# A graph network's edge sort: waits between the compare steps of five late stages on VectorE

## The chip, the cores and the metric

One NeuronCore of a Trainium2 chip runs the whole program. The metric is device time in microseconds (us), the median of three runs; one further execution was recorded by the hardware profiler, and all rows of the trace come from that one.

## The reference

Two rounds of a message-passing layer on a graph of 12500 nodes with 64 features and 400000 edges. The inputs are normalized first; each round gathers node rows by edge, sums the messages by `row`, and updates the nodes with a GRU cell:

```python
h = jnp.maximum(_layernorm(x, axis=-1), 0.0)
for t in range(2):
    src, dest = x[row], x[col]                    # x starts as h
    messages = jnp.concatenate([dest, src, edge_attr], 1) @ msg_W[t].T + msg_b[t]
    agg = jax.ops.segment_sum(messages, row, num_segments=12500)
    x = _gru_cell(agg, x, ...)
return x_in + x
```

The edges come ordered by `dst`; the sums go by `src` (`row`).

## The kernel before

The kernel regroups the edges by source node. C = 104 partitions hold 3847 edges each (padded to SORTED = 3848), and each partition sorts its own run. An edge is two 32-bit words, `v = 0` and `v = 1`, which are sorted as two independent arrays, so every compare step is four VectorE instructions: for each `v` a minimum (L1004) into the lower place and a maximum (L1005) into the higher one. Each of the four adds one to the semaphore `passed[v]`. Elements that a stage leaves alone are copied by ScalarE (L907, semaphore `carried[v]`). VectorE waits, ahead of a stage's first operation on `v`, for all `passed[v]` and `carried[v]` of the stage before; the two arrays alternate, so such a wait is normally over by the time it is reached.

The last nine stages are done twice: first on the lower half of each run (4 x 481 places), then on the upper half. With `UPPER_AT` as the number of the first step on the upper half and `LAST_STEP` = `UPPER_AT` + 8 as the first step of the final stage, the upper half's steps have 450, 706, 834, 898, 930, 946, 954 and 958 elements per instruction, and a final stage of two steps has 481 and 480.

What the sort feeds, in the same block of code:

- SyncE's queue (L766, L768) writes the sorted lower half to two places in HBM, `lower_dram` and `sorted_dram`, 1.6 MB each, when the lower half is done. It writes the upper half to `sorted_dram` (L770, 1.6 MB) when the upper half is done.
- GpSimd issues 49 indirect DMAs (L793), one for each pair of 128-node tiles. Each reads 104 start offsets `start_i[0:C, m]` out of SBUF and gathers 104 rows of 1040 bytes into `taken`. The first 22 (groups 0 and 1 of five, with 12 and 10 gathers) read `lower_dram` and wait for its write alone; the other 27 (groups 2, 3 and 4, with 12, 8 and 7) wait for both writes of `sorted_dram`. They are issued in one fixed order.
- VectorE's `decode(g)` (L1040 to L1057) waits for all gathers of group g, TensorE transposes the result (L816, L825), ScalarE copies it out (L922, L932), and VectorE's `split_attr` (L1064 to L1067) finishes a group. `decode(0)` comes behind the whole sort in VectorE's order. Operations inside `decode` and `split_attr` are chained: each one waits for the semaphore of the one ahead.
- Then the block ends, and the two rounds of message sums follow, which take the rest of the span, with TensorE, VectorE and ScalarE all busy.

Of the kernel before, what the change touches and what calls it, by code (L numbers as in the profile page):

```python
# [58 lines left out]
def wait(engine, sem, value):  # L59

    if not isinstance(value, int) or value > 0:
        engine.wait_ge(sem, value)  # L62
# [68 lines left out]
def build(nc, x, src, dst, attr, msg_W, msg_b, Wih, bih, Whh, bhh, out):  # L131
# [53 lines left out]
    with ExitStack() as ctx:  # L185
# [12 lines left out]
        def sem(name):  # L198
            return ctx.enter_context(nc.semaphore(name))
# [319 lines left out]
        UPPER_AT = LOWER_AT + sum(len(stage) for stage in LAST_STAGES[SPLIT_STAGE:])  # L519
        LAST_STEP = UPPER_AT + sum(len(stage) for stage in LAST_STAGES[SPLIT_STAGE:-1])  # L520
# [18 lines left out]
        passed = [sem(f"passed{v}") for v in range(2)]  # L539
# [104 lines left out]
        late_rooms = [late[:, v, :] for v in range(2)]  # L644
        WIDE = [n for ops, _ in stages() for n, width, _ in ops if width >= 880]
        PER_JOB = 13
        SUMS = 4
        MEAN = SUMS - (-NT // PER_JOB)
        SQUARES = MEAN + 2
        VAR = SQUARES - (-NT // PER_JOB)  # L650
        ROOT = VAR + 2
        NORMS = ROOT + 3
        HIGH = NORMS - (-NT // 8)
        LOW = HIGH + 4
        BUSY = [*range(SUMS, MEAN), *range(SQUARES, VAR), HIGH, HIGH + 1, LOW, LOW + 1]
        COUNTING = [job for job in range(MEAN, len(WIDE)) if job not in BUSY][:NB - EARLY]
# [11 lines left out]
        def some(job, n):  # L668
            return range(min(job * n, NT), min(job * n + n, NT))
# [50 lines left out]
        with nc.Block() as block:  # L720
# [108 lines left out]
            def _(act):  # L829
                def stray_job(n):  # L830
                    if n == 0:
                        act.wait_ge(limits_ready, 2)
                        act.wait_ge(lane_ready, 1)
                        act.wait_ge(counts_ready, EARLY)
                        nc.scalar.activation(beyond[:], lane_i, ACT.Relu, bias=limits[:, 0:1],
                                             accum_out=stray[:, 0:1]).then_inc(stray_ready, 1)
                    elif n == 1:
                        act.wait_ge(stray_ready, 1)
                        nc.scalar.activation(beyond[:], lane_i, ACT.Relu, scale=-1.0,
                                             accum_out=stray[:, 1:2]).then_inc(stray_ready, 1)  # L840
                    elif n == 2:
                        act.wait_ge(stray_ready, 2)
                        nc.scalar.activation(beyond[:], attr_in, ACT.Relu, bias=limits[:, 1:2],
                                             accum_out=stray[:, 2:3]).then_inc(stray_ready, 1)
                    else:
                        act.wait_ge(stray_ready, 3)
                        nc.scalar.activation(beyond[:], attr_in, ACT.Relu, bias=limits[:, 1:2], scale=-1.0,
                                             accum_out=stray[:, 3:4]).then_inc(stray_ready, 1)

                def row_sums(tiles):  # L850
                    act.wait_ge(rows_in, 32)
                    for t in tiles:
                        nc.scalar.activation(spread_out[:, t, :], h[:, t, 0:H], ACT.Copy, accum_out=total[:, t:t + 1]).then_inc(sums_done, 1)

                def square_sums(tiles):
                    act.wait_ge(sums_done, NT)
                    act.wait_ge(norms_ready, 1)
                    for t in tiles:
                        nc.scalar.activation(spread_out[:, t, :], h[:, t, 0:H], ACT.Square, bias=less_mean[:, t:t + 1],
                                             accum_out=squares[:, t:t + 1]).then_inc(sums_done, 1)  # L860
# [7 lines left out]
                def job_of(job):  # L868

                    half = slice(0, NT // 2) if job in (HIGH, LOW) else slice(NT // 2, NT)  # L870
                    if job < SUMS:
                        stray_job(job)
                    elif job < MEAN:
                        row_sums(some(job - SUMS, PER_JOB))
                    elif SQUARES <= job < VAR:
                        square_sums(some(job - SQUARES, PER_JOB))
                    elif job in (HIGH, HIGH + 1):
# [60 lines left out]
            def _(dve):  # L938
# [22 lines left out]
                for ops, moves in stages():  # L961
                    if ops[0][0] == FIRST_STEPS - 1:
                        dve.wait_ge(stray_ready, 4)
                        dve.wait_ge(low_ready, 2)
                    if ops[0][0] == UPPER_AT - 2:
                        dve.wait_ge(counts_ready, NB)
                        nc.vector.tensor_scalar(own_start[:, 0:1], lane_no[:], float(2 * LOWER), None, ALU.mult).then_inc(starting, 1)
                        nc.vector.tensor_scalar(own_start[:, 1:2], lane_no[:], float(2 * SORTED), None, ALU.mult).then_inc(starting, 1)
                        nc.vector.tensor_scalar(below_words[:], balance[:], -1.0, float(EW), ALU.mult, ALU.add).then_inc(starting, 1)
                        dve.wait_ge(starting, 3)  # L970
                        nc.vector.tensor_scalar(start_i[:, EARLY_PAIRS:NB], below_words[:, EARLY_PAIRS:NB], own_start[:, 1:2], None,
                                                ALU.add).then_inc(starting, 1)
                        nc.vector.tensor_scalar(capped[:], below_words[:, 0:EARLY_PAIRS], float(CAP), None, ALU.min).then_inc(starting, 1)
                        dve.wait_ge(starting, 5)
                        nc.vector.tensor_scalar(start_i[:, 0:EARLY_PAIRS], capped[:], own_start[:, 0:1], None,
                                                ALU.add).then_inc(starting, 1)
                    if ops[0][0] == LAST_STEP:
                        for v in range(2):
                            dve.wait_ge(passed[v], 2 * steps_done)
                            dve.wait_ge(carried[v], moves_done[v])  # L980
                    for n, _, places in ops:
                        if n == WIDE[MEAN + 1]:
                            dve.wait_ge(sums_done, NT)
                            nc.vector.tensor_scalar(less_mean[:], total[:], -1.0 / H, None, ALU.mult).then_inc(norms_ready, 1)
                        elif n == WIDE[VAR + 1]:
                            dve.wait_ge(sums_done, 2 * NT)
                            nc.vector.tensor_scalar(var[:], squares[:], 1.0 / H, EPS, ALU.mult, ALU.add).then_inc(norms_ready, 1)
                        elif n == WIDE[ROOT + 2]:
                            dve.wait_ge(sums_done, 2 * NT + 1)
                            dve.wait_ge(norms_ready, 2)  # L990
                            step(nc.vector.reciprocal(newton[:], std[:]))
                            step(nc.vector.tensor_tensor(newton[:], newton[:], var[:], ALU.mult))
                            step(nc.vector.tensor_tensor(newton[:], newton[:], std[:], ALU.add))
                            step(nc.vector.tensor_scalar(newton[:], newton[:], 0.5, None, ALU.mult))
                            step(nc.vector.reciprocal(rstd[:], newton[:]))
                            nc.vector.tensor_tensor(shift[:], less_mean[:], rstd[:], ALU.mult).then_inc(norms_ready, 1)
                        elif n == WIDE[HIGH + 3]:
                            dve.wait_ge(sums_done, 3 * NT + 3)
                            dve.wait_ge(stray_ready, 4)
                            nc.vector.tensor_tensor(rest, h[:, :, 0:H], parts[:, :, 0:H], ALU.subtract).then_inc(norms_ready, 1)  # L1000
                        for v, (low, high, low_to, high_to) in enumerate(places):
                            wait(dve, carried[v], moves_done[v])
                            wait(dve, passed[v], 2 * steps_done)
                            nc.vector.tensor_tensor(low_to, low, high, ALU.min).then_inc(passed[v], 1)  # L1004
                            nc.vector.tensor_tensor(high_to, low, high, ALU.max).then_inc(passed[v], 1)  # L1005
                    steps_done += len(ops)
                    moves_done = [done + len(some_moves) for done, some_moves in zip(moves_done, moves)]
# [872 lines left out]
```

## Time and profile before

| | us |
|---|---|
| median of three runs (lowest, highest) | 2292.99 (2291.53, 2293.34) |
| the profiled execution, its own time | 2290.76 |
| its span in the trace | 2288.8 |
| VectorE busy | 2132.3 (93%) |
| ScalarE busy | 1894.5 (83%) |
| TensorE busy | 1507.7 (66%) |
| GpSimd busy | 743.5 (32%) |

The share of an engine is an average over three quite different parts: sort with preparation (to about 649 us from the span's start), regrouping (to about 739 us), and the two rounds. In a timeline row the first number is the start, the second the duration (both in us), then the engine and line, the tiles written and read, their shapes, and in brackets how long the engine stood idle before it and what ended that. "SPq" is SyncE's DMA queue. Durations of GpSimd instructions include time in which they are held up.

### The profile page before, as it was taken

What the parts mean: (1) busy time and instruction counts of PE and PEld (TensorE: products, weight loads), DVE (VectorE), ACT (ScalarE), POOL (GpSimd) and SP (SyncE); (2) the same over time, 40 slices, a digit from 0 to 9 for tenths busy, and PEclk for the clock granted to TensorE, in tenths of its full rate; (3) what the DMA queues carried; (4) which work ended last, traced back from release to release, by engine and by line L of the source; (5) the groups of instructions that cost most, each with busy time, mean ns of one, the idle gap of its engine ahead of it and who ended that gap; (6) DMA issues with size and microseconds to landing.
All of it is one profiled execution on the core that took longest, in us unless ns stands there. A gap on an engine that the chain in (4) does not pass through costs nothing. (4 is left out here: it accounts for less than half of the span.)

```text
span 2288.8 us, 121076 instructions
## 1 busy us (share of the span) xinstructions
PE 1507.7 (66%) x43734; PEld 1405.6 (61%) x43734; DVE 2132.3 (93%) x3394; ACT 1894.5 (83%) x4474; POOL 743.5 (32%) x1245
## 2 busy tenths in 40 slices
PE   0000000000024899999999999958999999999996
PEld 0000000000013899999999999858999999999996
DVE  8999999999967899999999999958999999999996
ACT  4778795664124899999999999958999999999996
POOL 1000000000085666666666666621222222122222
PEclk9999999999999999999999999979999999999998
DMA  6100001210233676666667777636767777777773
GB/s 124 34 0 0 0 0 36 47 23 22 56 91 88 210 228 231 221 233 228 228 233 226 229 229 229 217 124 215 244 240 240 240 240 240 239 241 239 240 241 118
DMA packets 165648, 375.64 MB, mean 164 GB/s; under 512 B 70877, under 2 KB 87427, under 8 KB 165023
## 3 DMA queue, kind: packets, MB, share of 16 engines
q1 hardware_dynamic: 114427, 191.07, 26.9%
q0 software_dynamic: 49456, 181.94, 24.0%
q10 hardware_dynamic: 1708, 1.97, 0.3%
q8 instruction: 24, 0.39, 0.1%
q14 instruction: 33, 0.27, 0.0%
HBM read 358.39 MB, written 16.17 MB: 164 GB/s over the span
## 5 line engine op out<-in xcount | busy, mean ns | idle before, releaser
L1399 ACT ACTIVATE rows<-ps_rows 128x512 f16<-128x512 f32 (+1 forms) x2744 | 1362.3, 612 | 53.3 <-PE ps_rows L1298 42.9
L1503 DVE TENSOR_TENSOR src<-iota_units,src_lane 128x2048 f16<-128x2048 f16 (+2 forms) x784 | 801.4, 1022 | 26.6 <-PE ps_sum L1318 19.2
L1320 PE MATMUL ps_sum<-rows,src 128*64 128x132 f16 x10192 | 555.9, 222 | 9.0 <-issue 1.6
L1298 PE MATMUL ps_rows<-rows_next,planes 128*64 128x128 f16 x10192 | 535.4, 219 | 36.4 <-DVE planes L1499 21.3
L1298 PE MATMUL ps_rows<-rows_now,planes 128*64 128x128 f16 x10192 | 545.8, 219 | 19.7 <-ACT rows L1399 9.2
L1318 PE MATMUL ps_sum<-src,rows 128*64 128x128 f16 x10192 | 542.0, 220 | 4.8 <-ACT rows L1399 1.2
L1499 DVE TENSOR_SCALAR planes<-planes,lane_no 128x2048 f16<-128x2048 f16 (+2 forms) x784 | 515.8, 658 | 8.7 <-DMA planes<-lanes_dram 8.6
L816 PE MATMUL ps_src<-ident,late 104*64 104x104 f32 x98 | 19.9, 380 | 642.0 <-DVE late L1051 623.4
L1298 PEld LDWEIGHTS ps_rows<-rows_now,planes 128*64 128x64 f16 x10192 | 412.2, 110 | 41.1 <-ACT rows L1399 17.9
L1298 PEld LDWEIGHTS ps_rows<-rows_next,planes 128*64 128x64 f16 x10192 | 397.8, 109 | 60.6 <-DVE planes L1499 21.9
L816 PEld LDWEIGHTS ps_src<-ident,late 104*64 104x64 f32 x98 | 13.7, 162 | 648.1 <-DVE late L1051 624.0
L1320 PEld LDWEIGHTS ps_sum<-rows,src 128*64 128x64 f16 x10192 | 396.6, 110 | 18.1 <-ACT rows L1399 16.3
L1318 PEld LDWEIGHTS ps_sum<-src,rows 128*64 128x64 f16 x10192 | 386.2, 109 | 12.9 <-ACT rows L1399 12.5
L675 POOL DMA_DIRECT2D planes<-lanes_dram x392 | 226.5, 578 | 288.1 <-DVE planes L1499 273.7
L1223 POOL COPY copied<-h 128x64 f32 (+1 forms) x196 | 66.5, 340 | 522.0 <-PE ps_T L1333 512.9
L793 POOL DMA_INDIRECT taken<-lower_dram,start_i x22 | 44.9, 2040 | 581.1 <-issue 581.1
L1165 POOL COPY rows<-attr_room 128x32 f16 (+5 forms) x392 | 220.4, 562 | 0.8 <-PE ps_sum L1320 0.4
L324 ACT ACTIVATE taken<-taken 128x3847 bf16<-128x3847 int32 x49 | 171.0, 3490 | 14.6 <-issue 14.5
L1353 PE MATMUL ps_gates<-w_first,turned_now 128*64 128x256 f32 x784 | 122.1, 378 | 3.1 <-ACT turned_now L1417 1.7
L1355 PE MATMUL ps_gates<-w_second,turned_now 128*64 128x256 f32 x784 | 122.5, 379 | 1.1 <-issue 1.1
L1355 PEld LDWEIGHTS ps_gates<-w_second,turned_now 128*64 128x64 f32 x784 | 64.8, 137 | 19.9
L1417 ACT ACTIVATE turned_now<-ps_T 128x256 f32<-128x256 f32 (+1 forms) x196 | 70.7, 361 | 3.4 <-PE ps_T L1340 2.6
(213 smaller groups left out, 2200.3 us busy)
## 6 DMA issues: line engine op xcount, KB each, us to landing
planes<-lanes_dram POOLq DMA_DIRECT2D x196, 512.0 KB, 4.4
planes<-lanes_dram SPq DMA_DIRECT2D x194, 512.0 KB, 4.6
planes<-lanes_dram POOLq DMA_DIRECT2D x98, 448.0 KB, 4.6
planes<-lanes_dram SPq DMA_DIRECT2D x97, 448.0 KB, 4.6
planes<-lanes_dram POOLq DMA_DIRECT2D x98, 192.0 KB, 3.7
planes<-lanes_dram SPq DMA_DIRECT2D x97, 192.0 KB, 3.9
rows_now<-parts_dram SPq DMA_DIRECT2D x104, 32.0 KB, 1.7
rows_next<-parts_dram SPq DMA_DIRECT2D x104, 32.0 KB, 3.5
```

Of the source, the lines that this page charges most:

```text
L324: nc.scalar.activation(beyond[:], src_i[:], ACT.Sign, bias=below[:, m:m + 1], accum_out=balance[:, m:m + 1]).then_inc(counts_ready, 1)
L675: plain(engine.dma_start(lanes[q], lanes_dram[bass.ds(s, 1), slots_of_quarter(q)] .broadcast_to([P, n_slots(q)]))).then_inc(lanes_in_of[r] ...
L1165: plain(nc.gpsimd.tensor_copy(rows[:, at, 2 * H:2 * H + 2], attr_two[:, bass.ds(s, 1), at, :] .rearrange("p o j v -> p (o j) v"))).then_in ...
L1298: last = nc.tensor.matmul(ps_rows[(u + NU * b) % 4][half * SLOTS:(half + 1) * SLOTS, k * 2 * H:(k + 1) * 2 * H], dst1[q][:, (c - 2 * QUART ...
L1318: last = nc.tensor.matmul(ps_sum[b][at, 0:P], row[:, at], hot, start=(j == 0), stop=(j == J - 1))
L1320: last = nc.tensor.matmul(ps_sum[b][at, 0:width], hot[:, at], row, start=(j == 0), stop=(j == J - 1))
L1353: nc.tensor.matmul(ps_gates[at, to], turned_now[b][:, at], w_first[:, r, :], start=True, stop=False)
L1355: last = nc.tensor.matmul(ps_gates[at, to], turned_now[b][:, P + at.start:P + at.stop], w_second[:, r, :], start=False, stop=True)
L1399: nc.scalar.activation(rows_of_unit(u, b)[:, :, 0:2 * H], cut(ps_rows[(u + NU * b) % 4][:])[:, 0:n, :], ACT.Copy).then_inc(rows_ready, 1)
L1417: nc.scalar.activation(turned_now[b][:, 0:n], ps_T[:, 0:n], ACT.Copy).then_inc(T_ready, 1)
L1499: nc.vector.tensor_scalar(dst1[q], lanes[q], lane_no[:, 0:1], None, ALU.is_equal).then_inc(dst1_ready, 1)
L1503: nc.vector.tensor_tensor(src1[q][:], iota_units[:].rearrange("p (o l) k -> p o l k", o=1) .broadcast_to([P, pairs_now, P, 2]), src_lane[: ...
```

## The change

In the five stages with 898 to 958 elements (steps `UPPER_AT` + 3 to `LAST_STEP` - 1) each of the 20 VectorE operations waits until the one ahead of it has ended. The minimum for `v` waits for the maximum of the other array, the maximum waits for the minimum of the same array. Nothing else is touched.

```diff
         PER_JOB = 13
+        PAUSE_AFTER = 3
         SUMS = 4
...
+                        one_at_a_time = UPPER_AT + PAUSE_AFTER <= n < LAST_STEP
                         for v, (low, high, low_to, high_to) in enumerate(places):
                             wait(dve, carried[v], moves_done[v])
                             wait(dve, passed[v], 2 * steps_done)
+                            if one_at_a_time:
+                                dve.wait_ge(passed[1 - v], 2 * n + 2 * v)
                             nc.vector.tensor_tensor(low_to, low, high, ALU.min).then_inc(passed[v], 1)
+                            if one_at_a_time:
+                                dve.wait_ge(passed[v], 2 * n + 1)
                             nc.vector.tensor_tensor(high_to, low, high, ALU.max).then_inc(passed[v], 1)
```

## Rows read from the trace of the kernel before

**Rows 1.** The page: busy tenths of GpSimd in 40 slices; its lower-half gathers as a group.

```profile
POOL 1000000000085666666666666621222222122222
...
L793 POOL DMA_INDIRECT taken<-lower_dram,start_i x22 | 44.9, 2040 | 581.1 <-issue 581.1
```

**Rows 2.** Timeline of GpSimd, 600 to 725 us, 8 of 49 gathers.

```profile
623.72 19.27 POOL L793 DMA_INDIRECT taken<-lower_dram,start_i  x1 [574.71 <-issue]
643.30 1.45 POOL L793 DMA_INDIRECT taken<-lower_dram,start_i  x1 [0.30 <-issue]
645.05 1.41 POOL L793 DMA_INDIRECT taken<-lower_dram,start_i  x1 [0.30 <-issue]
...
650.21 0.98 POOL L793 DMA_INDIRECT taken<-lower_dram,start_i  x1 [0.30 <-issue]
...
674.02 0.99 POOL L793 DMA_INDIRECT taken<-lower_dram,start_i  x1 [0.30 <-issue]
675.31 0.98 POOL L793 DMA_INDIRECT taken<-sorted_dram,start_i  x1 [0.30 <-issue]
...
703.18 2.89 POOL L793 DMA_INDIRECT taken<-sorted_dram,start_i  x1 [0.30 <-issue]
...
718.88 1.36 POOL L793 DMA_INDIRECT taken<-sorted_dram,start_i  x1 [0.30 <-issue]
```

**Rows 3.** Timeline of VectorE, the end of the sort, 604 to 680 us.

```profile
620.92 1.10 DVE L1004 TENSOR_TENSOR late<-planes 128x898 f32<-128x898 f32 x1
...
640.75 1.16 DVE L1005 TENSOR_TENSOR late<-planes 128x958 f32<-128x958 f32 x1
642.11 1.03 DVE L1004 TENSOR_TENSOR planes<-late 128x481 f32<-128x481 f32 x1 [0.19 <-issue]
642.97 1.03 DVE L1005 TENSOR_TENSOR planes<-late 128x481 f32<-128x481 f32 x1
...
648.15 1.02 DVE L1005 TENSOR_TENSOR planes<-late 128x480 f32<-128x480 f32 x1
```

**Rows 4.** Timeline of VectorE, 648 to 770 us: regrouping, and where it stood idle.

```profile
663.16 0.96 DVE L1040 TENSOR_SCALAR late<-taken 104x1536 int32<-104x1536 int32 x1 [12.85 <-DMA taken<-lower_dram,start_i]
...
676.83 0.83 DVE L1040 TENSOR_SCALAR late<-taken 104x1280 int32<-104x1280 int32 x1 [5.26 <-DMA taken<-lower_dram,start_i]
...
695.99 0.96 DVE L1040 TENSOR_SCALAR late<-taken 104x1536 int32<-104x1536 int32 x1 [7.90 <-DMA taken<-sorted_dram,start_i]
...
722.13 0.25 DVE L1028 TENSOR_SCALAR planes<-taken 104x98 int32<-104x98 int32 x1 [1.12 <-DMA taken<-sorted_dram,start_i]
...
739.38 0.19 DVE L1573 MEMSET extras<- 128x64 f32 x2 [1.59 <-issue]
```

**Rows 5.** Groups by shape, 620.9 to 641.95 us: name, count, busy us, mean ns.

```profile
L1004 DVE TENSOR_TENSOR late<-planes 128x958 f32<-128x958 f32 x2 | 2.3, 1160 | 0.0
L1004 DVE TENSOR_TENSOR planes<-late 128x954 f32<-128x954 f32 x2 | 2.3, 1157 | 0.0
...
L1004 DVE TENSOR_TENSOR late<-planes 128x946 f32<-128x946 f32 x2 | 2.3, 1148 | 0.0
...
L1004 DVE TENSOR_TENSOR planes<-late 128x930 f32<-128x930 f32 x2 | 2.3, 1131 | 0.0
...
L1004 DVE TENSOR_TENSOR late<-planes 128x898 f32<-128x898 f32 x2 | 2.2, 1098 | 0.0
```

**Rows 6.** Timeline of VectorE, 702 to 708 us: three chained operations of `split_attr`.

```profile
704.53 0.70 DVE L1064 CAST late<-attr_room 128x1040 f16<-128x1040 f32 x1
705.26 1.24 DVE L1065 TENSOR_TENSOR attr_room<-attr_room,late 128x1040 f32<-128x1040 f32 x1
706.53 0.77 DVE L1066 TENSOR_SCALAR attr_room<-attr_room 128x1040 f16<-128x1040 f32 x1
```

**Rows 7.** Timeline of SyncE's DMA queue: the writes of both halves.

```profile
612.14 0.40 SPq L766 DMA_DIRECT2D lower_dram<-attr_room  x1
...
649.32 0.31 SPq L770 DMA_DIRECT2D sorted_dram<-planes  x1
```

**Rows 8.** DMA view, 660 to 661 us, SyncE's queue: packets, MB, share of 16 engines.

```profile
q1 hardware_dynamic: 2, 0.00, 0.1%
```

## Prediction, before the result was known

> **What bounds the kernel now.** I read GpSimd's row of 40 slices on the page first: it is empty for ten slices, then comes a block of gathers, and the two rounds follow. In the list of costliest groups the 22 gathers of the lower half have a mean of 2.04 us [rows 1], although one that runs undisturbed takes 0.98 us and starts 1.28 us behind the one ahead [rows 2]. A mean twice as long as the usual one hides an outlier, so I went to GpSimd's timeline: the first gather starts at 623.72 and takes 19.27 us, to 642.99 [rows 2].
>
> VectorE's timeline of the same stretch shows what it waits for. From 620.92 to 641.91 VectorE runs 20 operations of two SBUF inputs each with no idle time between, and the first hole is the 0.20 us ahead of 642.11 [rows 3]. The gather ends 1.08 us behind the start of that hole, about one undisturbed gather. So it stood still for some 18 us and moved when VectorE paused.
>
> Then I read who waits for the gathers. `decode(0)` on VectorE is idle for 12.85 us, group 1 for 5.26, group 2 for 7.90, group 4 for 1.12, each ended by a gather's DMA [rows 4]. From 642 to 720 us GpSimd issues gather behind gather with 0.30 us between, the last one ending at 720.24 [rows 2]; group 4 starts at 722.13, and the rounds begin at 739.38 [rows 4]. GpSimd's sequence of gathers therefore sets the end of the regrouping, and VectorE and ScalarE have slack in it. The rounds, from 739 to the end, are untouched and simply start earlier or later. The gain or loss is a shift of that start.
>
> **What the change costs on VectorE.** Twenty operations stop overlapping. Before, the first starts at 620.92 and the last ends at 641.91: 20.99 us. Their durations sum to 4 x (1.098 + 1.131 + 1.148 + 1.157 + 1.160) = 22.78 us [rows 5]. Between chained operations the trace shows 0.03 us from one's end to the next one's start (705.23 to 705.26, 706.50 to 706.53) [rows 6]; I take 0.035. The first operation also waits for the one ahead, which costs 0.12 us (it starts 0.09 us before that ends, and now 0.03 after). The stretch ends at 620.92 + 0.12 + 22.78 + 19 x 0.035 = 644.5 in place of 641.9: **2.6 us later**. All that is queued behind in VectorE's order moves by that: the final stage (its end goes from 649.17 to 651.8), SyncE's write of the upper half (from 649.32 to 651.95 [rows 7]), and the earliest start of `decode(0)`. ScalarE's copies of left-over elements move too, but are needed a stage later.
>
> **Does a gather get in at such a pause, and what does it cost VectorE?** At 703.18 a gather is held for 2.89 us and ends at 706.07 [rows 2]. VectorE's cast ends at 705.23 and the chained two-input operation starts at 705.26 [rows 6]. The gather ends 0.84 us behind the cast's end, 0.4 us before the two-input operation is over. So a chained pause of 0.03 us let it in, which is the very pause the change makes. The operation behind it took 1.24 us for 1040 elements, the same as its neighbours by length (1.16 for 958 [rows 3]: 82 more elements, 0.08 us), so letting the gather in cost nothing visible. In the final stage gathers also get in (1.45 us for each, one per two operations) and VectorE keeps its 0.86 us spacing [rows 2, 3]. The other end of the price is the hole at 642.11: 0.20 us instead of 0.035, if all of it was the gather's. I take 0; the high end is 0.17 us x 18 operations = 3.1 us. Below nothing is excluded, since a wait can't shorten an operation.
>
> **When are the 22 early gathers done?** The first is issued at 623.72, when `lower_dram` has landed, two or three operations into the new stretch. It gets in at the next pause (624.4). A gather ends about 0.87 us behind a pause and the next starts 0.30 us later, 1.17 us in all, against pauses every 1.13 to 1.20 us: whether it catches every pause or every second one is open. Every second one: 9 by 644.5, one more in the hole ahead of the final stage, 4 during it (one per two operations, as before), and 8 behind the sort at 1.28 us, plus some 3 us for running beside `decode(0)`: done at 666.4. Nearly every one: 16 by 644.5, 20 by 651.8, done at 655. Group 0's twelve are issued by 649 to 650 either way, so `decode(0)` starts right behind the sort, near 653.3, instead of 663.16.
>
> **When can the other 27 start?** They need the upper half in HBM. Before, its write was issued at 649.32 and its queue moved the last two packets between 660 and 661 [rows 8]: 11.2 us, with 9 gathers beside it. It was never waited for, because the first such gather came only at 675.31 [rows 2], 14.8 us later. Now: 651.95 + 11.2 = 663.2; not later than about 664 by these rows, and perhaps at 660.8 if fewer gathers compete (the two lower-half writes, twice the bytes, were issued at 612.14 and the first of them had landed by 623.72 [rows 2, 7]). So the 27 start at the later of 655 to 666.4 and 660.8 to 664. I take **664, against 675.31: 11.3 us earlier**.
>
> From there GpSimd does what it did before: 27 gathers in 44.9 us (675.31 to 720.24), 34.6 of it bare (27 x 1.28) and the rest from running beside `decode` and `split_attr`, which still happen there. `decode(1)` now starts about 1.5 us before the 27 instead of 1.5 us behind, worth under 1 us. VectorE and ScalarE don't become the bound: `decode(0)` begins 10 us earlier, and the 7.90 us that VectorE idled ahead of group 2 [rows 4] remain. The tail from the last gather to the rounds (720.24 to 739.38) moves as a whole.
>
> The Trainium skill bears on both questions. Its page "SBUF — State Buffer", section "Who interferes with whom", says that a VectorE instruction with two SBUF inputs contends with a GpSimd instruction that reads SBUF. The 19.27 us agree: a gather reads its offsets. The same page, in "SBUF: two separate sides", calls the shared ports an exclusive lock that is held for the whole instruction while the other side fully blocks. By that VectorE would lose some 0.87 us at each admission, and the change would come out slower; the worked time stands below as a rival. The undisturbed 1.24 us operation speaks against it.
>
> **The sum.** Profiled execution: its time is 2290.76, its span 2288.8, and 1.96 us lie outside. 2290.76 - 11.3 = 2279.5. The median of the runs is 2.23 above the profiled execution, so in that metric 2292.99 - 11.3 = **2281.7**. Bounds: start of the 27 at 660.8 gives 2278.5; at 666.4, or 664 with VectorE paying the full 3.1 us, 2284 to 2285; both together, 669.5, 2287.2.
>
> **The rivals.**
>
> *No admission.* The pause may be too short where two-input operations follow each other on both sides; the one at 705.23 had a cast ahead. Then the first gather still waits for the hole ahead of the final stage, now at 644.5, and everything shifts by 2.6 us: 2295.6. For it: 17 boundaries between 623.9 and 640.8 without idle time let nothing in. Against: those boundaries overlap, so there was no pause at all.
>
> *Each admission stops VectorE (the slower side).* If the gather holds the ports until it ends, VectorE loses 0.87 us at each of 18 pauses and 4 times in the final stage: 19 us and the 2.6, so the sort ends at 670.9. The early gathers are then done, but the upper half lands at about 671 + 11.2 = 682, against the 675.31: 6.9 us later, 2300. The point from which it decides is that slack of 14.8 us: the change loses once the sort ends over 14.8 us later, that is (14.8 - 2.6) / 18 = 0.68 us per admission.
>
> *Admitted, but the price eats most of it.* With 0.4 us per admission the sort ends 2.6 + 7.2 later and the 27 start near 671: 2288.7.
>
> **Chances.** This kernel's measurement tells about 0.2% (4.6 us) from no change. Forecast (2278 to 2287): 0.82. No admission: 0.08. Stopped by each admission: 0.06. Price eats most: 0.04, which is within 4.6 us. That gives faster 0.82, same 0.12, slower 0.06. The range 2277.5 to 2287 takes in the bounds of the open terms and leaves out the rivals, under 0.2 in all.
>
> **What would show each step.** Right: the first gather ends near 625.3 instead of 642.99; several gathers lie between 625 and 644; the 20 operations keep 1.10 to 1.16 us with 0.03 to 0.04 us between; the final stage ends near 651.8; `decode(0)` starts near 653 with under 4 us of idle time before it; the first gather from `sorted_dram` starts near 664 and has been waiting for a DMA; the rounds begin near 728. Wrong: a gather of some 20 us that ends near 645.4 (no admission); operations of about 2 us, or holes near 0.9 us between them (stopped); a start of the 27 near 675 for another reason, such as a slower write of the upper half; or group 2 no longer waiting for a gather, which would mean that VectorE or ScalarE has become the bound.

## The result and the profile after

| | before | with the change |
|---|---|---|
| median of 7 runs, us | 2291.53 | 2282.18 |
| lowest and highest | 2289.23 to 2295.40 | 2280.03 to 2283.86 |
| profiled execution, span | 2288.8 | 2278.6 |

The ratio is 0.9958, 95% interval 0.9946 to 0.9969: 0.42% faster. The medians lie 9.4 us apart, the spans 10.2.

GpSimd's timeline answers to [rows 2]. The first gather of the lower half takes 1.97 us where it took 19.27, and further ones lie between it and the end of the sort:

```profile
623.08 1.97 POOL L794 DMA_INDIRECT taken<-lower_dram,start_i  x1 [574.69 <-issue]
625.35 1.88 POOL L794 DMA_INDIRECT taken<-lower_dram,start_i  x1 [0.30 <-issue]
627.53 0.98 POOL L794 DMA_INDIRECT taken<-lower_dram,start_i  x1 [0.30 <-issue]
...
631.39 1.93 POOL L794 DMA_INDIRECT taken<-lower_dram,start_i  x1 [0.30 <-issue]
...
656.24 1.63 POOL L794 DMA_INDIRECT taken<-lower_dram,start_i  x1 [0.30 <-issue]
664.30 1.39 POOL L794 DMA_INDIRECT taken<-sorted_dram,start_i  x1 [6.43 <-DMA sorted_dram<-planes]
...
707.93 1.37 POOL L794 DMA_INDIRECT taken<-sorted_dram,start_i  x1 [0.30 <-issue]
```

The 22 are done at 657.87; then GpSimd waits 6.43 us for the write of the upper half. So the start of the 27 others is now set by that write: issued at 652.24 on SyncE's queue (649.32 before), waited for until 664.30.

```profile
652.24 0.31 SPq L771 DMA_DIRECT2D sorted_dram<-planes  x1
```

VectorE's timeline answers to [rows 3 and 4]; the two lengths of the pause can be read off its starts:

```profile
619.35 1.03 DVE L1011 TENSOR_TENSOR planes<-late 128x834 f32<-128x834 f32 x1
...
621.64 1.09 DVE L1011 TENSOR_TENSOR late<-planes 128x898 f32<-128x898 f32 x1
622.87 1.09 DVE L1008 TENSOR_TENSOR late<-planes 128x898 f32<-128x898 f32 x1
624.00 1.09 DVE L1011 TENSOR_TENSOR late<-planes 128x898 f32<-128x898 f32 x1
...
643.68 1.16 DVE L1011 TENSOR_TENSOR late<-planes 128x958 f32<-128x958 f32 x1
645.02 1.02 DVE L1008 TENSOR_TENSOR planes<-late 128x481 f32<-128x481 f32 x1 [0.19 <-DVE late L1011]
...
651.08 1.01 DVE L1011 TENSOR_TENSOR planes<-late 128x480 f32<-128x480 f32 x1
...
653.26 0.96 DVE L1046 TENSOR_SCALAR late<-taken 104x1536 int32<-104x1536 int32 x1
...
664.75 0.83 DVE L1046 TENSOR_SCALAR late<-taken 104x1280 int32<-104x1280 int32 x1 [3.08 <-DMA taken<-lower_dram,start_i]
...
685.16 0.96 DVE L1046 TENSOR_SCALAR late<-taken 104x1536 int32<-104x1536 int32 x1 [9.15 <-DMA taken<-sorted_dram,start_i]
...
711.27 0.25 DVE L1034 TENSOR_SCALAR planes<-taken 104x98 int32<-104x98 int32 x1 [1.20 <-DMA taken<-sorted_dram,start_i]
...
728.51 0.19 DVE L1579 MEMSET extras<- 128x64 f32 x2 [1.59 <-issue]
```

Ahead of a maximum the pause is 0.04 us (622.87 + 1.09 = 623.96 to 624.00), ahead of a minimum 0.14 (622.73 to 622.87). The first gather ends at 625.05, 1.09 us behind the start of the 0.04 us pause at 623.96; before, it ended 1.08 us behind the start of the 0.20 us hole. So the short pause let it in. `decode(0)` follows the sort without idle time, where it was idle for 12.85 us. The rounds begin at 728.51 instead of 739.38, 10.9 us earlier; 0.6 of that is no effect of the change, since in this execution VectorE reached the five stages that much earlier. The last operation ahead of them starts at 619.35, against 619.98 in the kernel before:

```profile
619.98 1.03 DVE L1005 TENSOR_TENSOR planes<-late 128x834 f32<-128x834 f32 x1
```

### The profile page after: what moved, and what is told of

The parts are those of the page before. It is cut to its first block and busy times, and to the rows that moved or that the text cites. A ratio compares the mean times of both kernels' runs of the same rounds, so it can differ in the third digit from the quotient of the medians.

```text
span 2278.6 us, 121076 instructions
## 1 busy us (share of the span) xinstructions
PE 1506.2 (66%) x43734; PEld 1403.7 (62%) x43734; DVE 2135.0 (94%) x3394; ACT 1893.7 (83%) x4474; POOL 724.3 (32%) x1245
## 3 DMA queue, kind: packets, MB, share of 16 engines
q10 hardware_dynamic: 1708, 1.97, 0.3%
## 5 line engine op out<-in xcount | busy, mean ns | idle before, releaser
L1304 PEld LDWEIGHTS ps_rows<-rows_now,planes 128*64 128x64 f16 x10192 | 406.4, 110 | 40.9 <-ACT rows L1405 17.3
L1326 PEld LDWEIGHTS ps_sum<-rows,src 128*64 128x64 f16 x10192 | 391.5, 110 | 20.0 <-ACT rows L1405 17.1
L794 POOL DMA_INDIRECT taken<-lower_dram,start_i x22 | 28.4, 1291 | 581.1 <-issue 581.1
```

The source lines that it names most:

```text
L1304: last = nc.tensor.matmul(ps_rows[(u + NU * b) % 4][half * SLOTS:(half + 1) * SLOTS, k * 2 * H:(k + 1) * 2 * H], dst1[q][:, (c - 2 * QUART ...
L1326: last = nc.tensor.matmul(ps_sum[b][at, 0:width], hot[:, at], row, start=(j == 0), stop=(j == J - 1))
```

## The experiments

The theory taken from the prediction: a gather needs a moment in which VectorE runs no two-input operation, each pause lets one in, and letting it in costs VectorE nothing. The rivals: VectorE is held up by each admission; something other than the pause lets the gathers in. Ratios are against the kernel before, with 95% intervals. All the short diffs are against the changed kernel or, where it says so, against the kernel before.

### The pauses without the gathers

```diff
                     pool.wait_ge(landed, count)
+                    if g == 0:
+                        for v in range(2):
+                            pool.wait_ge(passed[v], 2 * ALL_STEPS)
```

> The changed kernel, but GpSimd's first gather also waits for the end of the whole sort, so the 20 paused operations run with no gather beside them. In the changed kernel these 20 took 24.3 us (620.51 to 644.84) where 22.8 of durations and 0.035 us per pause were expected. Theory (the pauses themselves cost this, a gather that gets in costs VectorE nothing): the 20 operations again take 24.2 to 24.4 us. Rival (VectorE is held up by each gather that gets in): 23.3 to 23.5 us. Both: the first gather starts near 652.3, the 22 are done near 683.5 (22 x 1.28 and 3 us for running beside decode), the 27 start there and the rounds near 748 instead of 728.5: some 8 us slower than before, ratio 1.003 to 1.004. If the gain came from the pauses and not from the gathers in them, it would be kept: 0.996.

Measured: 1.0046 (1.0030 to 1.0061). VectorE's timeline of this kernel, the first of the 20 operations, the last, and the one behind, then GpSimd's first gather:

```profile
620.83 1.09 DVE L1011 TENSOR_TENSOR late<-planes 128x898 f32<-128x898 f32 x1
...
643.94 1.16 DVE L1014 TENSOR_TENSOR late<-planes 128x958 f32<-128x958 f32 x1
645.29 1.03 DVE L1011 TENSOR_TENSOR planes<-late 128x481 f32<-128x481 f32 x1 [0.19 <-DVE late L1014]
```

```profile
653.39 1.21 POOL L797 DMA_INDIRECT taken<-lower_dram,start_i  x1 [604.69 <-issue]
```

The 20 take 620.83 to 645.10, 24.27 us, against 24.33 with the gathers in between: an admission costs VectorE nothing that can be seen here, and the 0.8 us above the 23.5 of my forecast come from the longer pause ahead of each minimum. The hole of 0.19 us ahead of the final stage is there as well, with no gather near it, so it was never the price of one. The first gather started at 653.39, the 22 were done at 685.1 and the rounds began at 749.6; both were expected 1.6 us earlier. Pauses with nothing to let in are a loss.

### One pause

```diff
-                            if one_at_a_time:
-                                dve.wait_ge(passed[1 - v], 2 * n + 2 * v)
+                            if n == UPPER_AT + 5 and v == 0:
+                                dve.wait_ge(passed[1], 2 * n)
...
-                            if one_at_a_time:
-                                dve.wait_ge(passed[v], 2 * n + 1)
```

> One wait in place of twenty: only the first operation of the 946-element stage waits for the end of the one ahead. Theory (a pause lets in the gather that is waiting, and operations without a pause let in none): the first gather ends within 1 us of that pause, near 630, the second starts 0.3 us later and is held until the hole ahead of the final stage, near 642: 12 us. The 22 are done one gather earlier than before, so the rounds begin 1.0 to 1.5 us earlier: ratio 0.9993 to 0.9997. Rival (once GpSimd has got in, it keeps getting in): several gathers of about 1 us lie between 630 and 642, and half of the gain or more appears: ratio 0.997 or lower.

Measured: 0.9972 (0.9961 to 0.9983), two thirds of the gain from one wait. GpSimd's timeline:

```profile
623.13 6.54 POOL L794 DMA_INDIRECT taken<-lower_dram,start_i  x1 [574.71 <-issue]
629.96 1.82 POOL L794 DMA_INDIRECT taken<-lower_dram,start_i  x1 [0.30 <-issue]
632.09 1.78 POOL L794 DMA_INDIRECT taken<-lower_dram,start_i  x1 [0.30 <-issue]
```

and VectorE's, behind the pause:

```profile
628.71 1.15 DVE L1008 TENSOR_TENSOR late<-planes 128x946 f32<-128x946 f32 x1
629.77 1.14 DVE L1009 TENSOR_TENSOR late<-planes 128x946 f32<-128x946 f32 x1
630.83 1.14 DVE L1008 TENSOR_TENSOR late<-planes 128x946 f32<-128x946 f32 x1
```

The theory falls in its second half. The first gather is held until the pause (628.58 to 628.71), but the second gets in with no pause: it ends at 631.78, 0.95 us behind the start of the operation at 630.83, which overlaps the one ahead by 0.08. From there on one gather gets in per two operations, every 2.1 us. So back-to-back operations do let gathers in; what they kept out was the first. The rival was right in the main, with gathers of 1.8 us instead of 1.

### Half of the pauses, and a copy in place of a pause

```diff
-                            if one_at_a_time:
-                                dve.wait_ge(passed[1 - v], 2 * n + 2 * v)
```

> Half of the pauses: the maximum waits for the minimum, but the minimum waits for nothing new. In the changed kernel the pause ahead of a maximum is 0.035 us, that ahead of a minimum 0.04 or 0.14 us. Theory (the pause is what costs, the start of the 27 gathers is set by the landing of the upper half, 12 us behind the end of the sort): the 20 operations take 21.0 + 10 x 0.13 = 22.3 us, the sort ends 2 us earlier than in the changed kernel, one gather gets in per pair of operations, 9 or 10 by the end of the stretch, and the 22 are done near 664; the 27 start between 662.5 and 665, as in the changed kernel or 1.5 us earlier. Ratio against before 0.995 to 0.9965. If every pause were needed for the 22, the 27 would wait for GpSimd and not for the write, and start 2 us or more later: ratio 0.997.

Measured: 0.9949 (0.9936 to 0.9963). The 20 operations took 22.2 us. Ten gathers had started by the end of the stretch and the 27 started at 664.63, straight behind the 22nd and not behind the write:

```profile
664.63 0.98 POOL L794 DMA_INDIRECT taken<-sorted_dram,start_i  x1 [0.30 <-issue]
```

What the sort gained, GpSimd's slower count of gathers took.

The next kernel has no new wait; ahead of each of the 20 operations, where the two waits stood, is

```diff
+                                nc.vector.tensor_copy(idle[:, <a column of its own>], lane_no[:])
```

> No new wait; in its place a copy of one column (one input, 128x1) stands ahead of each of the 20 operations. Theory (a gather needs VectorE to leave two-input operations for a moment, whatever fills the moment): gathers get in at the copies, the first one ends near 626, and the 27 start near 663 to 665. The copies cost 20 x 0.07 to 0.15 us. Ratio 0.995 to 0.9965. Rival (VectorE must have nothing under way, only a wait does that): the first gather is held until the hole ahead of the final stage, near 644, and the time is 1.4 to 3 us above before: ratio 1.0006 to 1.0013.

Measured: 0.9958 (0.9945 to 0.9972). GpSimd's first gather and VectorE's operations around it:

```profile
623.16 1.58 POOL L795 DMA_INDIRECT taken<-lower_dram,start_i  x1 [574.72 <-issue]
```

```profile
623.57 0.15 DVE L1011 COPY idle<-lane_no 128x1 f32<-128x1 f32 x1
623.63 1.09 DVE L1012 TENSOR_TENSOR late<-planes 128x898 f32<-128x898 f32 x1
```

The gather ends at 624.74, 1.17 us behind the start of the copy; VectorE was never empty. An operation of one input opens the way as well as a wait, at 0.06 us each, and the 27 started at 664.44.

### Is it the first gather of the program?

In the kernel before, with no pause, one more gather of 104 rows of `x`: first in the preparation, then in front of the 22.

```diff
+                nc.gpsimd.indirect_dma_start(
+                    out=first_try, out_offset=None, in_=x,
+                    in_offset=bass.IndirectOffsetOnAxis(ap=lane_no_i[0:C, 0:1], axis=0))...
+                pool.wait_ge(taken_in[0], 16)
```

> The kernel before with no pause at all, and one more gather of 104 rows of x in the preparation, near 30 us from the start, long ahead of the sort, into a tile that is not yet in use. With one pause only the first of the 22 gathers was held; those behind it got in once per two operations, with no pause. Theory 1 (only the first gather of the whole program needs VectorE to stand still): the first of the 22 is no longer held, ends within 2 us of its start near 623.5, the others follow every 2.1 us, the 22 are done between 662 and 665, the 27 start there, and VectorE's sort is as in the kernel before: ratio 0.994 to 0.9955. Theory 2 (every gather that comes after GpSimd has waited for a semaphore needs it): it is held again until the hole near 642: ratio 1.0.

> As the run with the gather in the preparation, but the additional gather is issued near 605 us, 18 us ahead of the first of the 22, while VectorE runs the last stage of the lower half, whose strided operations of 481 elements let gathers in. Theory 1 (first gather of the program): the additional one takes 1.5 to 3 us, the first of the 22 is not held; ratio 0.994 to 0.9955. Theory 2 (first gather after a wait of GpSimd): the first of the 22 is held until near 642; ratio 1.0. If it is a matter of how long GpSimd stood idle, this run gains and the one with the gather in the preparation doesn't.

Measured: 1.0003 (0.9994 to 1.0012) and 1.0004 (0.9995 to 1.0014). GpSimd's timelines, first the one with the gather in the preparation, then the other:

```profile
7.34 1.21 POOL L396 DMA_INDIRECT edge_sums<-in_x_dram,lane_no_i  x1 [1.04 <-issue]
623.24 19.27 POOL L799 DMA_INDIRECT taken<-lower_dram,start_i  x1 [574.52 <-DMA lower_dram<-attr_room]
```

```profile
605.60 1.71 POOL L789 DMA_INDIRECT edge_sums<-in_x_dram,lane_no_i  x1 [557.00 <-issue]
623.14 19.24 POOL L798 DMA_INDIRECT taken<-lower_dram,start_i  x1 [15.82 <-DMA lower_dram<-attr_room]
```

A gather that ended 615 or 16 us earlier changes nothing: the first of the 22 is held for 19.2 us again. It is not the first use. What was left is that GpSimd had been at rest, for 15.82 us in the second kernel, against 0.30 us between gathers that get in.

### Rest or no rest

One pause ahead of the 930-element stage (`n == UPPER_AT + 4 and v == 0` in the condition above):

> One wait, ahead of the first operation of the 930-element stage (near 624.4), the first such place at which lower_dram has landed. As with one pause a stage later, but 4.2 us or two gathers earlier: the first gather ends near 625.3, the next ones follow every 2.1 us, the sort ends 0.2 us later than in the kernel before and 2.7 us earlier than in the changed one, the 22 are done near 663, and the 27 start near 663 to 664.5. If GpSimd's count of gathers is now the bound, and not the landing of the upper half (649.3 + 12 = 661), the rounds begin within 1 us of those of the changed kernel: ratio 0.9945 to 0.996.

Measured: 0.9950 (0.9936 to 0.9965); gathers every 2.1 us from 625.86 on, the 27 from 664.72, with no wait for the write:

```profile
664.72 0.97 POOL L794 DMA_INDIRECT taken<-sorted_dram,start_i  x1 [0.30 <-issue]
```

With this kernel as the base, a rest put in the middle:

```diff
                     for m in range(group[0] // 2, group[-1] // 2 + 1):
+                        if m == 3:
+                            pool.wait_ge(passed[1], 2 * (UPPER_AT + 6))
                         nc.gpsimd.indirect_dma_start(
```

> The kernel with one pause ahead of the 930-element stage, where the gathers got in every 2.1 us from 625 on, and one more wait on GpSimd: its fourth gather waits until the 946-element stage has been done (near 633), some 3 us after the third has ended. VectorE runs back to back there. Theory (rest shuts the next gather out): the fourth gather is held from 633 until the hole near 641.8, the count at the hole is 4 in place of 10, and the 27 start 6 x 1.28 = 7 to 8 us later than with the one pause, near 672: ratio 0.998 to 0.999. Rival (one admission opens the way for good): the fourth ends within 2 us of 633, the 27 start 1.5 to 2.5 us later than with the one pause: ratio 0.9955 to 0.9965.

Measured: 0.9983 (0.9974 to 0.9993). GpSimd's timeline, then VectorE's next hole:

```profile
628.47 1.75 POOL L796 DMA_INDIRECT taken<-lower_dram,start_i  x1 [0.30 <-issue]
634.40 8.56 POOL L796 DMA_INDIRECT taken<-lower_dram,start_i  x1 [4.18 <-DVE late L1011]
643.26 1.64 POOL L796 DMA_INDIRECT taken<-lower_dram,start_i  x1 [0.30 <-issue]
...
672.32 0.98 POOL L796 DMA_INDIRECT taken<-sorted_dram,start_i  x1 [0.30 <-issue]
```

```profile
642.29 1.03 DVE L1010 TENSOR_TENSOR planes<-late 128x481 f32<-128x481 f32 x1 [0.19 <-issue]
```

After 4.18 us of rest the fourth gather is shut out for 8.56 us and ends at 642.96, 0.86 us behind the start of the hole (642.10 to 642.29), although the three ahead of it had got in. The 27 start 7.6 us later than with the one pause (0.5 of it because VectorE reached the five stages that much later in this execution). The counterpart, in the kernel before with no pause anywhere: eleven small gathers keep GpSimd going until `lower_dram` has landed.

```diff
+                for k in range(11):
+                    nc.gpsimd.indirect_dma_start(
+                        out=first_try[:, 16 * k:16 * k + 16], out_offset=None, in_=x.rearrange("n (a o) -> (n a) o", o=16),
+                        in_offset=bass.IndirectOffsetOnAxis(ap=lane_no_i[0:C, 0:1], axis=0))...
```

> The kernel before, no pause anywhere, and 11 small additional gathers (104 rows of 64 bytes of x) issued back to back from near 605 us on, so that GpSimd is not at rest when lower_dram lands near 623. Theory (a gather is shut out when it comes to a VectorE that runs two-input operations back to back after GpSimd has been at rest; one that follows another by 0.3 us gets in at the next or second boundary): the eleven end between 621 and 627; if after 623.2, the first of the 22 follows by 0.3 us and ends within 2 us, with no pause, and the rest come every 2.1 us; the 27 start between 664 and 669 and the ratio is 0.995 to 0.9975. If the eleven are done before lower_dram lands, GpSimd rests and the first is held until 642: ratio 1.0. Rival (something in the first gather of lower_dram itself): it is held until 642 even without a rest.

Measured: 0.9940 (0.9927 to 0.9954), a median of 2278.13 us with the kernel before at 2290.85 beside it.

```profile
621.96 1.70 POOL L790 DMA_INDIRECT edge_sums<-in_x_dram,lane_no_i  x1 [0.30 <-DMA lower_dram<-attr_room]
623.97 1.74 POOL L798 DMA_INDIRECT taken<-lower_dram,start_i  x1 [0.30 <-issue]
626.01 1.77 POOL L798 DMA_INDIRECT taken<-lower_dram,start_i  x1 [0.31 <-issue]
...
663.85 0.98 POOL L798 DMA_INDIRECT taken<-sorted_dram,start_i  x1 [0.30 <-issue]
```

The first gather of `lower_dram` follows the eleventh by 0.30 us and takes 1.74, among the same back-to-back operations that held it for 19.27 us before. These two runs show that what GpSimd did just before decides: after a rest the gather is shut out, and both a pause of VectorE and gathers without a rest let it in. Two things stay open. In every rest here GpSimd was waiting for a semaphore that had not yet come, so the rest itself can't be told from such a wait (the kernel with the eleven small gathers has the wait for `lower_dram` too, but it was over when GpSimd reached it). And why a rest matters is not shown. One row bears on it: with VectorE idle, the first gather behind a rest took 1.21 us (653.39 in the kernel with the gathers withheld), and undisturbed gathers that follow another by 0.30 us take 0.98. Whether VectorE keeps out what is done in those 0.23 us was not tried.

### The lower half's second write later

```diff
+                sp.wait_ge(lower_out, 16)
                 sp.dma_start(sorted_rows[:, 0:LOWER, :], final_lower[0:C, 0:LOWER, :]).then_inc(sorted_out, 16)
...
-                            if one_at_a_time:
+                            if (n - UPPER_AT, v) in ((3, 1), (4, 0)):
                                 dve.wait_ge(passed[1 - v], 2 * n + 2 * v)
...
-                            if one_at_a_time:
-                                dve.wait_ge(passed[v], 2 * n + 1)
```

> One more step: the write of the lower half to sorted_dram is issued only when its write to lower_dram has landed, so that the two no longer share the DMA engines, and two waits (second minimum of the 898-element stage, first minimum of the 930-element stage) let the first gather in. lower_dram lands near 620 to 621 instead of 623.1; the first gather starts 2 to 3 us earlier, which is one gather more by the end of the sort; the second write lands near 630 to 632, long before it is needed. If the gathers are the bound, the 27 start 1 to 2 us earlier than with the one pause, near 662; if the landing of the upper half is, nothing is gained over it. Ratio 0.994 to 0.9955.

Measured: 0.9951 (0.9937 to 0.9965). The second write went out at 621.64, 10.3 us behind the first, and the first gather started at 622.64, only 0.5 us earlier than with the one pause, where 2 to 3 were expected. The write to `lower_dram` gains little by having the queue to itself: from its issue to the first gather 11.3 us, against 11.6 with the one pause. The 27 started at 663.38, 1.3 us earlier, which the times can't tell from the one pause.

Half of the pauses, one pause (the one ahead of the 930-element stage), the later write and the eleven small gathers all have lower medians than the change (2278 to 2280 us against 2282), but their intervals overlap its own; only against the kernel before are they faster beyond doubt. In these four and in the change the 27 start within 1.4 us of each other (663.38 to 664.72). Two things are traded: few pauses end the sort up to 3 us earlier, many let GpSimd finish the 22 earlier. With all twenty the 27 wait for the write; with few they wait for GpSimd's count.

## Why the prediction was right, step by step

- *What bounds.* Right: the first gather's stall set the start of the 27, and the rounds moved with it. Groups 2 and 4 still wait for gathers, for 9.15 and 1.20 us.
- *Cost on VectorE.* Mis-sized: 2.6 us forecast, 3.5 measured (from the last operation ahead of the stretch to the sort's end 29.2 us before, 619.98 to 649.17, and 32.7 after, 619.35 to 652.09). The failing term is the pause of 0.035 us, taken from chained operations with one wait. Ahead of a minimum stand three waits, and the pause is 0.14: ten times 0.1 us. Whether it is the number of waits or the semaphore of the other array that makes it longer is not shown.
- *Price of an admission.* Right at 0, shown by the run with the gathers withheld; the hole of 0.20 us that gave the high end of 0.17 was no gather's. By the Trainium skill's page "SBUF — State Buffer", section "SBUF: two separate sides", the side that comes second fully blocks while the other's instruction runs. For GpSimd the rows show more than that: the first gather was held for 19.27 us, over 17 boundaries between instructions. For VectorE they show no block: 24.33 us with gathers, 24.27 without.
- *The 22.* Within the bounds: done at 657.9, between 655 and 666.4, and nearer to the 655 that goes with nearly every pause used. Of the fifteen that started ahead of the final stage eleven took 0.98 us and four 1.9.
- *Why a gather gets in.* Right for the change, wrong as a rule. "A chained pause let it in, which is the very pause the change makes" holds for the first gather. The row it was read from, the gather at 703.18, could not show that: this gather followed another by 0.30 us, and the single pause showed that such gathers need none. That a gather behind a rest gets in at a pause was shown by the hole of 0.20 us alone, and that 0.04 us is enough by no row, so this step came out right by some luck. Against the rival of no admission I wrote that the 17 boundaries let nothing in because they overlap. They let gathers in once one has got in, as the single pause showed; what they shut out is a gather after a rest. Since the change pauses throughout, the forecast didn't hang on this. A forecast for fewer pauses would have failed, as mine for the single pause did.
- *Start of the 27.* Right: 664 forecast, 664.30 measured, or 664.9 with the 0.6 us that this execution was ahead. With these, the write was issued 0.9 us later than forecast because of the longer pauses. From its issue to the 27 it took 12.06 us. My reading of the last packets gave 11.2, which makes 663.2; the 664 was the upper end by the rows, and that margin covered the difference.
- *The 27 and the tail.* Right: 45.0 us (664.30 to 709.30) against 44.9; from there to the rounds 19.2 against 19.1. `decode(1)` started 0.45 us behind the 27, not 1.5 us ahead of them, with no cost to be seen.
- *The sum.* 11.3 forecast. The rounds begin 10.9 us earlier, 10.2 without the 0.6; the 0.9 us of the pauses are nearly all of the difference. The rounds themselves took 1550.1 us against 1549.4, so the spans differ by 10.2. The medians differ by 9.4, with runs that scatter by 4 to 6 us within a kernel. The forecast median of 2281.7 is nearer to the measured 2282.18 than the gain is, and that is luck: it was counted from 2292.99, the median of three runs, where seven runs give 2291.53.

## What to carry to other kernels

When one instruction in a group has a mean far above the others, find it in the timeline, and see in the next engine's timeline what happened when it moved. A wait that slows a busy engine can pay if it lets a queue behind another engine start, but ask how much of it does the work: here one wait of twenty, at the right place, gained as much as all of them (0.9950 against 0.9958). Before the rule is used elsewhere, take away the pauses one by one, and look at what the held instruction had done before.

## What the hardware did that was not expected

- An indirect DMA that GpSimd issues after a rest (4.2 us and more here) among back-to-back VectorE operations with two SBUF inputs of 898 to 958 elements got in at none of the 5 to 17 boundaries it met. One that followed another by 0.30 us got in every second boundary, with 1.8 us in place of 0.98. How long a rest must be, and why it matters, stays open; nothing between 0.30 and 4.18 us was tried.
- Behind a rest of 557 us a gather got in among the strided operations of 481 elements: 1.71 us at 605.60.
- A copy of one column (0.06 us of VectorE's time) opens the way like a wait does.
- Between the end of the operation ahead and the start of one that waits for it lay 0.04 us where one wait stood in front of the instruction and 0.14 us where three did.
